# Sinks and value bias as rows of the compressed values, in an attention and mixture-of-experts layer on one core

## The chip, the cores and the metric

The kernel runs on 1 core of one Trainium2 chip. The metric is the device time of one execution in microseconds (us). Three runs of the kernel before took 1284.94, 1286.75 and 1297.5 us; the median is 1286.75 us.

## The reference

One transformer layer with adaptive layer norm, on S = 2048 tokens of width 256, in float32. Both halves have the form `x = x + gate * f(layernorm(x) * (1 + c) + s)`, where the gates, scales and shifts come from one small matrix product.

Attention, 16 heads of width 128 (a head's query is `q`):

```
q, lk, lv = h @ Wq + bq, h @ Wlk + blk, h @ Wlv + blv          # per head; rmsnorm and rotation on q and lk
entries   = softmax-weighted mean of each 16 tokens of h        # C = 128 entries
ck, cv    = rotated rmsnorm(entries @ Wk + bk), entries @ Wv + bv
attn      = softmax([q . ck (entries that end at or before the token), q . sink_k])
ctx_c     = attn[..., :C] @ cv + attn[..., C:] * sink_v
ctx_l     = softmax(q . lk over the last 129 tokens) @ lv
out       = (0.5 * (ctx_c + ctx_l)) @ Wo + bo
```

Feed-forward: a router picks 4 of 16 experts for each token (width 176 each) with weights that sum to 1, and a shared expert (width 704) with a sigmoid gate is added. All are `silu(h @ gate) * (h @ up) @ down`.

Two terms matter for the change. The last column of `attn` times `sink_v` is a vector of rank one for each head. The value bias `blv` enters `ctx_l` with weight one, since those probabilities sum to one.

## The kernel before, in words

Matrix products are made in three parts: each operand is a high part (a cast to a shorter float type, on ScalarE) and a low part (operand minus high part, on VectorE), and TensorE adds low x high, high x high and high x low.

**Attention.** The heads form 4 groups of 4 and the tokens 16 tiles of 128, so the loop has 64 steps: step u is tile `u % 16` of group `u // 16`. The loop is a software pipeline written out by hand (`run_steps`, and a `step` function for each engine). In step u TensorE scores tile u (`score`, L428), turns the probabilities of tile u-1 (`turn_probs`, L446), makes its context (`context`, L460; L480 is its last product), transposes the rotated queries and keys of tile u+1 (`turn_qk`, L421; L425 is the transpose), projects tile u+2 and multiplies the context of tile u-1 by Wo. ScalarE does casts, squares and exponentials (`exps`, L647). VectorE (its `step` is L927) begins with `inverses(u-1)` (L853), which waits for the exponentials, takes reciprocals of the sums (L860), and scales the compressed probabilities (L864 or L867). `bias`, `rotate_own`, `swap_parts`, `mean_square` and `rotate_add` for tile u+1 follow. GpSimd does three things in a step: `normalise` (L1122, the local probabilities of two heads times `inv`, released by the same semaphore `inv_ready` as VectorE's L864 or L867), `scale_k` (a power at L1126, and L1129, the keys times their inverse norm), which `turn_qk` waits for, and `factor_q` (L1134).

The compressed scores of a tile have `width(u)` = 8 (tile + 1) columns. Where they are few, the tile is `paired`: high and low parts of `cv` lie in the two halves of the 128 rows, and one product does the work of two. The sink's probability is kept by `keep_sink` (L869; the product is L872) in `sink_prob` for all tiles, and `sink_shares` makes Wo's product with the sinks and the value bias, gives `sink_out`.

**After the loop** (`ff`, from L1166) SyncE loads the router weights, the shared expert's weights `sh_raw` (2.3 MB) and constants. For all 16 tiles TensorE turns `sink_prob` and multiplies it by `sink_out` (L1341), VectorE adds the shares to `x_acc` (L1631), takes statistics (L1636) and `moments` (L109), and GpSimd the inverse deviation. VectorE normalises four groups of four tiles (`norm`, L1657 and L1662), TensorE turns them, and VectorE makes the low part (`low_h2`, L1669). Router logits, softmax and the choice of experts follow. The shared expert has 24 groups g: `up(g)` and `down(g)` on TensorE, `weigh(g)` (L1683 and L1685) on VectorE. The routing is cut into `select`, `combine`, `place`, `positions` and `tile_owners`, one behind each of the first five `weigh`, with the low parts of the shared weights (`sh_low`, L1800) between. `positions` writes `idx` (L1751), on which GpSimd's 64 indirect scatters of rows wait (L1606). When these and the last `down` are done, SyncE loads `xs_t` and then the late experts' weights (L1310, L1284), and 79 tiles of routed tokens follow; GpSimd adds each tile's rows to accumulators in memory (L1613). A last stage adds three accumulators and stores the output.

Each engine takes its instructions in the order written; all waits are on semaphores.

Of the kernel before, what the change touches and what calls it, by code (L numbers as in the profile page):

```python
# [13 lines left out]
P = 128  # L14
S = 2048
HID = 256
KH = HID // P
NH = 16
# [39 lines left out]
KC = P // 2 + P // R  # L58
# [23 lines left out]
def build(nc, d):  # L82
    with ExitStack() as ctx:
# [15 lines left out]
        sink_prob = sb("sink_prob", [P, NT, NH + 1])  # L99
# [97 lines left out]
        cv_both = put("cv_both", [P, HD], F32R)  # L197
# [9 lines left out]
        wo_raw = over("wo_raw", where["w_split"], [P, NH, HID])[:]  # L207
        sv_bias = over("sv_bias", where["w_split"] + 4 * NH * HID, [P, NH, P])[:]
# [20 lines left out]
        def little(name, shape):  # L229
# [13 lines left out]
        bmask = little("bmask", [P, C // NT + 1])  # L243
        row_on = bmask[:, C // NT:C // NT + 1]
# [10 lines left out]
        (c_in, ident_in, trig_in, wc_in, kv_in, sink_in, identb_in, wfirst_in, exp_c, c_spread, bo_zeroed, zeroed, pool_const, tables_done, wo_in, nmr_ready, xhat_ready, wc_ready, lg_summed,  # L255
# [4 lines left out]
            "c_in ident_in trig_in wc_in kv_in sink_in identb_in wfirst_in exp_c c_spread bo_zeroed zeroed pool_const tables_done wo_in nmr_ready xhat_ready wc_ready lg_summed "  # L260
# [11 lines left out]
                 "out_done acc_done sv_in sv_zeroed sv_set sv_used sink_sum")  # L272
# [17 lines left out]
        def rows_of(u):  # L290

            return P if paired(u) else max(width(u), KC)

        def paired(u):

            return width(u) < P // 2
# [17 lines left out]
        with nc.Block() as block:  # L314
            @block.sync
            def _(sp):
# [35 lines left out]
                sp.wait_ge(bo_zeroed, 1)  # L352
                load(sink_out[BIAS_ROW:BIAS_ROW + 1, :], "bo", sink_in)
# [11 lines left out]
                for e in range(3, NPRE):  # L365
                    sp.dma_start(xs[(e - 3) * 2 * P:(e - 2) * 2 * P, :].rearrange("(t p) n -> p t n", p=P), bc(pads, 1, 2)).then_inc(filled, 16)
                    sp.wait_ge(s["w_low"], e)
                    if e == 4:
                        sp.sem_clear(range(c_in.num, x_in[1].num + 1))
# [13 lines left out]
                load(blvT, "blvT", s["sv_in"])  # L383
                sp.wait_ge(s["w_staged"], 16 * NPRE)
# [3 lines left out]
            def _(pe):  # L388
# [57 lines left out]
                def turn_probs(u, parts, nxt2=True):  # L446
# [7 lines left out]
                    for c in parts:  # L454
                        lo, n = (LC, rows_of(u)) if c == 2 else (c * P, P)
# [4 lines left out]
                def context(u, nxt2=True):  # L460
                    pe.wait_ge(s["v_out"], u + 1)
# [3 lines left out]
                    n = rows_of(u)  # L465
                    ent = [probT_ent[0:n, part, :, :].rearrange("p h t -> p (h t)") for part in range(2)]
                    if paired(u):
                        cvs = [cv_both[:], None, cv_both[:]]
# [335 lines left out]
            def _(dve):  # L804
# [122 lines left out]
                def step(u, prev=True, nxt=True, nxt2=True, weights=True, outs=True):  # L927
# [12 lines left out]
                    if prev:  # L940
                        keep_sink(u - 1)
# [1020 lines left out]
```

## Time and profile before

| | |
|---|---|
| median of 3 runs | 1286.75 us |
| the profiled execution's own time | 1291.54 us |
| its span, first to last instruction | 1289.7 us |
| TensorE busy | 1174.4 us, 91% |
| VectorE busy | 955.1 us, 74% |
| ScalarE busy | 892.1 us, 69% |
| GpSimd busy | 514.8 us, 40% |
| granted TensorE clock, mean | 0.959 of full speed |
| memory read and written | 65.25 MB and 40.66 MB |

PE is TensorE, DVE is VectorE, ACT is ScalarE, POOL is GpSimd, SPq is the queue of SyncE. L867 is line 867 of the kernel before. A busy share is an average over stages; what limits a stage is read from its own window and from the chain of waits in it.

### The profile page before, as it was taken

How to read it: one execution, taken by the hardware profiler on the slowest of the kernel's cores; microseconds unless marked ns; L12 is line 12 of the kernel's file. 1: busy time of each engine (PE TensorE's matmuls, PEld its weight loads, DVE VectorE, ACT ScalarE, POOL GpSimd, SP SyncE). 2: the span in 40 equal slices, each digit the busy share in tenths (PEclk: the TensorE clock that was granted, in tenths of full speed). 3: DMA queues.
4: the chain of work that ended last, by engine and by line, in shares of the span. 5: the costliest groups of instructions: out<-in, count | busy, mean ns of one | idle time of the engine just before them, and what ended most of it. 6: DMA issues, size and time to landing. Idle time of an engine off the chain costs nothing. (4 is left out here: it accounts for less than half of the span.)

```text
span 1289.7 us, 24379 instructions
## 1 busy us (share of the span) xinstructions
PE 1174.4 (91%) x7501; PEld 1020.1 (79%) x7501; DVE 955.1 (74%) x2588; ACT 892.1 (69%) x3221; POOL 514.8 (40%) x416
## 2 busy tenths in 40 slices
PE   4979999999999999999999999988679977899990
PEld 3868888888888888888888888877357866789890
DVE  6468787877878787887878787873986557777763
ACT  3469989899998989999988989883323325444430
POOL 3124333433433333433334343430107754566661
PEclk9789999999999999999999999999799989899995
DMA  8062011111111111111110000001005457577768
GB/s 257 1 188 71 29 39 30 37 30 37 30 36 33 33 33 33 39 29 37 30 49 22 1 2 1 2 1 71 12 1 191 164 177 219 95 117 124 123 102 276
DMA packets 74031, 90.32 MB, mean 70 GB/s; under 512 B 14577, under 2 KB 66002, under 8 KB 73554
## 3 DMA queue, kind: packets, MB, share of 16 engines
q1 hardware_dynamic: 58738, 67.37, 17.0%
q0 software_dynamic: 14448, 19.31, 9.0%
q10 hardware_dynamic: 720, 2.10, 0.4%
q8 instruction: 64, 1.05, 0.3%
q14 instruction: 61, 0.50, 0.1%
HBM read 65.25 MB, written 40.66 MB: 82 GB/s over the span
## 5 line engine op out<-in xcount | busy, mean ns | idle before, releaser
L653 ACT ACTIVATE prob<-psum,nmx,rstd_q 128x256 f32<-128x256 f32 (+16 forms) x512 | 243.0, 520 | 0.0
L1122 POOL TENSOR_TENSOR prob<-prob,inv 128x512 f32<-128x512 f32 x64 | 86.8, 1356 | 285.7 <-DVE inv L860 285.7
L1126 POOL TENSOR_TENSOR rstd<-ms_eps,half_const 128x4 f32<-128x4 f32 x64 | 88.3, 1380 | 189.7 <-DVE ms_eps L818 189.7
L417 PE MATMUL psum<-w_split,h_now 128*128 128x512 f32 x384 | 159.4, 415 | 3.3 <-DVE h_now L919 3.3
L1613 POOL DMA_INDIRECT acc<-y_out,xs_t x79 | 124.6, 1578 | 84.5 <-DVE y_out L1858 78.7
L419 PE MATMUL psum<-w_split,h_now 128*128 128x512 f32 x384 | 153.8, 401 | 0.0
L418 PE MATMUL psum<-w_split,h_now 128*128 128x512 f32 x384 | 153.4, 399 | 0.0
L632 ACT ACTIVATE squares<-qk_tok 128x128 f32<-128x128 f32 x512 | 152.2, 304 | 0.7 <-DVE qk_tok L811 0.4
L477 PEld LDWEIGHTS psum<-probT,v_ring 128*128 128x128 f32 x1024 | 119.2, 191 | 16.3 <-ACT probT L675 16.3
L477 PE MATMUL psum<-probT,v_ring 128*128 128x128 f32 x1024 | 128.9, 279 | 0.2
L653 ACT ACTIVATION_READ_ACCUMULATOR prob<-psum,nmx,rstd_q 128x1 f32 x512 | 121.5, 237 | 0.0
L457 PE MATMUL psum<-ident,prob 128*128 128x128 f32 (+7 forms) x768 | 104.7, 272 | 1.6 <-DVE prob L867 1.4
L417 PE MATMUL psum<-keys,qT 128*128 128x266 f32 (+15 forms) x256 | 102.4, 400 | 0.0
L632 ACT ACTIVATION_READ_ACCUMULATOR squares<-qk_tok 128x1 f32 x512 | 99.0, 193 | 0.0
L1606 POOL DMA_INDIRECT xs<-rows,idx x64 | 69.4, 1084 | 72.0 <-DVE idx L1751 52.8
L457 PEld LDWEIGHTS psum<-ident,prob 128*128 128x128 f32 (+7 forms) x768 | 90.1, 138 | 4.3 <-DVE prob L867 1.8
L1134 POOL TENSOR_TENSOR rstd<-ms_eps,half_const 128x4 f32<-128x4 f32 x64 | 64.6, 1010 | 57.4 <-DVE ms_eps L820 57.4
L419 PEld LDWEIGHTS psum<-w_split,h_now 128*128 128x128 f32 x384 | 73.2, 191 | 17.4
L417 PEld LDWEIGHTS psum<-w_split,h_now 128*128 128x128 f32 x384 | 73.3, 191 | 15.3 <-DVE h_now L919 3.5
L418 PEld LDWEIGHTS psum<-w_split,h_now 128*128 128x128 f32 x384 | 73.9, 193 | 12.2
L675 ACT COPY probT<-psum 128x512 f32<-128x512 f32 x128 | 68.7, 589 | 20.8 <-PE psum L457 20.8
L418 PE MATMUL psum<-keys,qT 128*128 128x266 f32 (+15 forms) x256 | 80.7, 315 | 0.0
(312 smaller groups left out, 3592.5 us busy)
## 6 DMA issues: line engine op xcount, KB each, us to landing
xs<-in_pads SPq DMA_DIRECT2D x45, 273.0 KB, 3.4
xs_t<-xs SPq DMA_DIRECT2D x79, 136.5 KB, 2.6
w_stage<-in_w_groups SPq DMA_DIRECT2D x48, 96.0 KB, 1.9
acc<-in_pads SPq DMA_DIRECT2D x2, 2176.0 KB, 14.8
w_ex<-in_w_ex SPq DMA_DIRECT2D x9, 480.0 KB, 9.4
stage<-in_w_ex SPq DMA_DIRECT2D x7, 608.0 KB, 4.8
sh_raw<-in_w_sh SPq DMA_DIRECT2D x1, 2304.0 KB, 8.4
x_acc<-in_x SPq DMA_DIRECT2D x2, 1024.0 KB, 7.5
```

Of the source, the lines that this page charges most:

```text
L417: t.matmul(out, lhs[1], rhs[0], start=start, stop=free, skip_group_check=free)
L418: t.matmul(out, lhs[0], rhs[0], start=False, stop=free, skip_group_check=free)
L419: last[0] = t.matmul(out, lhs[0], rhs[1], start=False, stop=stop, skip_group_check=free)
L457: ins = t.transpose(psum[0:n, t_banks[c], h * P:(h + 1) * P], prob[:, h, lo:lo + n], ident[:])
L477: t.matmul(psum[:, V_BANK, h * P:(h + 1) * P], v_ring[:, slot_of_v(u, c), h * HD:(h + 1) * HD], probT[:, c, h, :], start=False, stop=True, ...
L632: ins = a.activation(squares[:, h, :], qk_tok[:, m, h, :], ACT.Square, accum_out=ms[:, m, h:h + 1])
L653: ins = a.activation(prob[:, h, lo + to:hi + to], psum[:, SC_BANK + h, lo:hi], ACT.Exp, bias=nmx[:, c, h:h + 1], scale=rstd_q[:, h:h + 1], ...
L675: a.copy(to.rearrange("p h t -> p (h t)"), psum[0:n, t_banks[c], :]).then_inc(s["p_ready"], 1)
L1122: g.tensor_tensor(prob[:, heads, at], prob[:, heads, at], bc(inv[:, 0, heads], 2, 2 * P), ALU.mult).then_inc(s["prob_ready"], 1)
L1126: g.tensor_tensor(rstd[:, 0, :], ms_eps[:, 0, :], half_const[:, 0:HG], ALU.pow).then_inc(s["rstd_ready"], 1)
L1606: g.indirect_dma_start(xs[:], bass.IndirectOffsetOnAxis(ap=idx[:, c:c + 1], axis=0), rows[:, i, :], None).then_inc(f["scattered"], 16)
L1613: g.indirect_dma_start(acc[i % NACC][:], bass.IndirectOffsetOnAxis(ap=xs_t[:, i % NXS, ROW - 1:ROW].bitcast(U32), axis=0), y_out[:, i % NY ...
```

## The change

**Rows of the compressed values.** The sinks' and value biases' vectors become eight rows of the compressed values, in rows that no entry needs in tiles 0 to 14; `cv_both` and the new `cv_sink` hold them for each group. Their factors are columns of `prob`: ones for the bias, set in tile 0, and for the sink one small product a tile (two in paired tiles, 0 to 5), written ahead of the scaling of the probabilities. Tile 15 needs all 128 rows and keeps the old way. `keep_sink` runs for it alone. Tile 6 is no longer paired.

```diff
-            return width(u) < P // 2
+            return width(u) <= PAIR_ROW                      # P // 2 - 2 * P // R = 48
...
+                    def own_rows(row):
+                        return flat[:, LC + row:LC + row + (HG - 1) * (LW + 1) + 1:LW + 1]
                     if tile_of(u) == 0:
-                        v.memset(ent[:, :, :, width(u):P // 2 - P // R], 0.0)
-                    if width(u) == P // 2:
-                        v.memset(prob[:, :, LC + width(u):LC + KC], 0.0)
+                        v.memset(prob[:, :, LC + width(u):LC + P // 2 - 1], 0.0)
+                        v.memset(prob[:, :, LC + P // 2 + width(u):LC + P], 0.0).then_inc(s["ones_set"], 1)
+                        dve.wait_ge(s["ones_set"], group_of(u) + 1)
+                        for row in (PAIR_ROW + HG, P // 2 + PAIR_ROW + HG, FULL_ROW):
+                            v.memset(own_rows(row), 1.0)
+                    if width(u) == PAIR_ROW + P // R:
+                        v.memset(prob[:, :, LC + width(u):LC + FULL_ROW], 0.0)
                     v.reciprocal(inv[:], sums[:]).then_inc(s["inv_ready"], 1)
                     dve.wait_ge(s["inv_ready"], u + 1)
+                    if tile_of(u) < NT - 1:
+                        for row in ((PAIR_ROW, P // 2 + PAIR_ROW) if paired(u) else (FULL_ROW + HG,)):
+                            v.tensor_tensor(own_rows(row), prob[:, :, LC - 1 + shift(u)], inv[:, 1, :], ALU.mult)
...
-                    if prev:
+                    if prev and tile_of(u - 1) == NT - 1:
                         keep_sink(u - 1)
```

Ahead of the loop GpSimd adds the masked `cv` to the loaded rows, ScalarE casts the high parts, and in step 0 VectorE and GpSimd make the low parts:

```diff
+                pool.wait_ge(s["rows_in"], 16)
+                pool.wait_ge(s["cv_on"], 1)
+                for n in (1, 0):
+                    g.tensor_tensor(sink_rows[:, n, :, :], sink_rows[:, n, :, :], bc(cv_masked[:, n, :], 1, NG), ALU.add).then_inc(s["sums_ready"], 1)
```

**In the loop.** GpSimd adds the gated output bias `bo` to `x_acc` in steps 17 to 32. In the last 14 steps VectorE takes the statistics of the tile two steps back (`keep_stats`), with the first half's moments, and GpSimd its inverse deviation. SyncE loads `sh_raw` into the place of `hT` once `h_split` reaches 64:

```diff
+                    if u - 2 >= NU - NT:
+                        keep_stats(u - 2)
...
+                sp.wait_ge(s["h_split"], NU)
+                load(sh_raw[:], "w_sh", s["sh_early"])
```

**After the loop.** Only the last tile still gets a share, statistics and the second half's moments, behind `norm(0)`. GpSimd makes the low parts of the shared weights:

```diff
+                    split_shared(pool, g, 0).then_inc(f["sh_split"], 1)
+                    pool.wait_ge(f["var2"], 1)
+                    rstd_half(1).then_inc(f["rstd2"], 1)
+                    for j in range(1, NSH):
+                        split_shared(pool, g, j).then_inc(f["sh_split"], 1)
...
                     norm(0)
+                    last_tile()
```

The routing on VectorE is one run, with `weigh` cut in two halves, and TensorE's `rank` one group earlier:

```diff
+                    select()
+                    weigh(0)
+                    first_slots()
+                    weigh_low(0)
+                    all_slots()
+                    place()
+                    weigh(1)
+                    combine()
+                    weigh_low(1)
+                    write_weights()
+                    positions()
+                    for g in range(2, NGT):
+                        weigh(g)
+                        weigh_low(g)
+                        if g == 2:
+                            shared_gates()
                         elif g == 3:
-                            positions()
-                        elif g == 4:
                             tile_owners()
```

TensorE turns the first two routed tiles ahead of the last `down`; SyncE loads eight tiles of rows once the scatters are done, then waits for `down_done`, and loads three late experts' weights ahead of `store_acc(3)`. VectorE's `evacuate(3)` moves behind the first two `h_low`:

```diff
+                        if g == NGT - 1:
+                            pe.wait_ge(f["e_ready"], 1)
+                            expert(0)
+                            expert(1)
+                            pe.wait_ge(f["su_done"], NGT - 1)
+                            turn_h(0)
+                            pe.wait_ge(f["su_done"], NGT)
+                            turn_h(1)
+                        down(g)
...
+                    sp.wait_ge(f["scattered"], 16 * NT * TOPK)
+                    for t in range(NXS):
+                        load_xs(t)
                     sp.wait_ge(f["down_done"], NGT)
-                    sp.wait_ge(f["scattered"], 16 * NT * TOPK)
-                    for t in range(4):
-                        load_xs(t)
```

## Rows read from the trace of the kernel before

**Rows 1.** Windows: start:end, length, busy of each engine, PEclk, DMA share, GB/s.

```profile
68.00:895.50 827.50, 812.88 (x5400) 709.09 (x5400) 645.85 (x1617) 728.92 (x2827) 302.62 (x253) 0.99 0.12 34
...
1056.00:1266.00 210.00, 181.73 (x1185) 165.59 (x1185) 148.34 (x576) 86.83 (x255) 124.64 (x79) 0.94 0.70 133
```

**Rows 2.** Timeline of POOL and PE: start us, us, engine, instruction, [idle before].

```profile
291.30 1.04 POOL L1129 TENSOR_TENSOR qk_rot<-qk_rot,rstd 128x512 f32<-128x512 f32 x1
292.49 0.71 PE L425 MATMUL psum<-ident,qk_rot 128*128 128x128 f32 x5
...
619.23 1.04 POOL L1129 TENSOR_TENSOR qk_rot<-qk_rot,rstd 128x512 f32<-128x512 f32 x1
620.56 1.04 PE L425 MATMUL psum<-ident,qk_rot 128*128 128x128 f32 x8
...
860.37 1.04 POOL L1129 TENSOR_TENSOR qk_rot<-qk_rot,rstd 128x512 f32<-128x512 f32 x1
861.86 1.04 PE L425 MATMUL psum<-ident,qk_rot 128*128 128x128 f32 x8
...
280.10 1.09 PE L425 MATMUL psum<-ident,qk_rot 128*128 128x128 f32 x8 [0.26 <-POOL qk_rot L1129]
```

**Rows 3.** The same of DVE and POOL, one step of the loop.

```profile
613.68 0.52 DVE L867 TENSOR_TENSOR prob<-prob,inv 128x352 f32<-128x352 f32 x1
613.72 1.38 POOL L1122 TENSOR_TENSOR prob<-prob,inv 128x512 f32<-128x512 f32 x1 [4.17 <-DVE inv L860]
...
617.40 0.16 DVE L872 TENSOR_TENSOR sink_prob<-prob,inv 128x4 f32<-128x4 f32 x1
617.47 0.16 DVE L818 TENSOR_SCALAR ms_eps<-ms 128x4 f32<-128x4 f32 x1
```

**Rows 4.** Two lines of POOL: duration ns min/median/max, first and last start.

```profile
L1129 POOL TENSOR_TENSOR qk_rot<-qk_rot,rstd x64: 1038/1040/1041, 45.1 to 860.4; 128x512 f32<-128x512 f32 x64
L1122 POOL TENSOR_TENSOR prob<-prob,inv x64: 1081/1364/1548, 83.1 to 886.4; 128x512 f32<-128x512 f32 x64
```

**Rows 5.** Timeline of POOL and DVE, before the loop and at its end.

```profile
45.15 1.04 POOL L1129 TENSOR_TENSOR qk_rot<-qk_rot,rstd 128x512 f32<-128x512 f32 x1
45.18 1.29 DVE L919 TENSOR_TENSOR h_now<-hT,h_now 128x256 fp32r<-128x256 f32 x1 [0.97 <-ACT h_now L624]
...
886.36 0.69 DVE L867 TENSOR_TENSOR prob<-prob,inv 128x512 f32<-128x512 f32 x1
886.40 1.54 POOL L1122 TENSOR_TENSOR prob<-prob,inv 128x512 f32<-128x512 f32 x1 [17.01 <-DVE inv L860]
886.97 1.00 DVE L872 TENSOR_TENSOR sink_prob<-prob,inv 128x4 f32<-128x4 f32 x1
```

**Rows 6.** Timeline of ACT and DVE, the first instructions on `consts` and of `norm`.

```profile
904.97 0.22 ACT L1498 CAST w_rt_split<-w_rt 128x34 fp32r<-128x34 f32 x1 [6.76 <-DMA consts<-in_consts]
911.06 1.66 DVE L1657 SCALAR_TENSOR_TENSOR h_tmp<-x_acc,ln_mean,ln_mod 128x256 f32<-128x256 f32 x4
```

**Rows 7.** Timeline of DVE, first and last instruction of the routing.

```profile
933.57 0.44 DVE L1693 COPY lg<-psum 128x272 f32<-128x272 f32 x1 [0.51 <-PE psum L1363]
...
964.66 0.20 DVE L1751 CAST idx<-pos_f 128x64 uint32<-128x64 f32 x1
```

**Rows 8.** Timeline of PE; then the chain of waits (start us, us, what).

```profile
1051.91 0.55 PE L1403 MATMUL psum<-w_sh,act_split 128*128 128x256 f32 x1 [2.69 <-DVE act_split L1685]
...
1053.46 2.51 DMA xs<-rows,idx
1057.84 0.42 SPq L1310
```

**Rows 9.** Timeline of DVE and PE ahead of the loop; a line of DVE as rows 4.

```profile
64.20 0.35 DVE L1082 SCALAR_TENSOR_TENSOR ck<-ck,ck_t,rows 128x128 f32<-128x128 f32 x1 [0.66 <-POOL ck_t L1158]
68.12 0.28 PE L441 MATMUL psum<-mask,ident_b 128*128 128x256 bf16 x1 [2.22 <-DVE keys L1099]
...
L857 DVE MEMSET prob<- x4: 378/378/378, 82.6 to 690.1; 128x384 f32 x4
```

More of the change, by code:

```diff
@@ L57 @@
 LC = 2 * P + 2
-KC = P // 2 + P // R
+PAIR_ROW = P // 2 - 2 * P // R
+FULL_ROW = P - P // R
 LW = LC + C
@@ L1264, in product, with split_shared, cols @@
                 return nc.tensor.matmul(out, lhs[0], rhs[1], start=False, stop=stop)
+            def split_shared(eng, e, j):
+                eng.wait_ge(f["sh_high"], 1)
+                for lo, parts, width in ((j * P, 2 * KH, P), (2 * KH * SHW + j * HID, 1, HID)):
+                    def cols(t):
+                        if parts == 1:
+                            return t[:, lo:lo + width]
+                        return t[:, 0:parts * SHW].rearrange("p (c n) -> p c n", c=parts)[:, :, lo:lo + width]
+                    ins = e.tensor_tensor(cols(w_sh[:, 1, :]), cols(sh_raw[:]), cols(w_sh[:, 0, :]).bitcast(F32), ALU.subtract)
+                return ins
             def wait_added(eng, t):
@@ L1406, in down @@
                         ins.then_inc(f["down_done"], 1)
-                    up(0)
-                    for g in range(NGT):
-                        if g + 1 < NGT:
-                            up(g + 1)
-                        if g == 1:
-                            rank()
-                        down(g)
                     e_at = {}
@@ L1472, in down_r @@
                         ins.then_inc(f["y_done"], 1)
-                    pe.wait_ge(f["e_ready"], 1)
-                    expert(0)
-                    turn_h(0)
-                    expert(1)
-                    turn_h(1)
+                    up(0)
+                    for g in range(NGT):
+                        if g + 1 < NGT:
+                            up(g + 1)
+                        if g == 0:
+                            rank()
+                        if g == NGT - 1:
[7 more added lines that the diff above has]
+                        down(g)
                     gate_up(0)
@@ L1714, in select, with first_slots, all_slots @@
                         link(v.tensor_tensor(sel[:], rep[:, :, 0:E], pr[:, :, 0:E], ALU.not_equal))
+                    def first_slots():
+                        link(v.tensor_tensor(slots[:, 1, :, 9:8 + E], sel[:, :, 1:E], sel[:, :, 0:E - 1], ALU.add))
+                        link(v.tensor_copy(slots[:, 1, :, 8:9], sel[:, :, 0:1]))
+                    def all_slots():
+                        for n, step in enumerate((2, 4, 8)):
+                            a, b = slots[:, 1 - n % 2, :, :], slots[:, n % 2, :, :]
+                            link(v.tensor_tensor(b[:, :, 8:8 + E], a[:, :, 8:8 + E], a[:, :, 8 - step:8 + E - step], ALU.add))
+                        link(v.tensor_tensor(slot_of[:], slots[:, 0, :, 8:8 + E], sel[:], ALU.mult))
                     def combine():
@@ L1865, in _ @@
                     h_low(1)
+                    evacuate(NTG - 1)
                     act_mul(0)
```

224 lines of the change are left out of this document (115 added, 109 removed).

## The prediction, made before the changed kernel ran

> **What bounds the kernel now.** I read the stage windows first [rows 1]. From 68 to 895.5 us, the 64 steps of the attention loop, TensorE is busy 813 of 827.5 us at a granted clock of 0.99: the loop is TensorE's. VectorE is busy 646 us of it and ScalarE 729, so neither is full, but a chain through both may still be close. The timeline of single steps shows how close [rows 2]. TensorE's transposes of the rotated keys (L425) need GpSimd's scaled `qk_rot` (L1129). That product ends at 292.34 and the transposes start at 292.49; 620.27 and 620.56; 861.41 and 861.86. So the chain L425, ScalarE's evacuations and exponentials, VectorE's inverses, bias and rotation, GpSimd's scaling, and L425 again is only 0.15 to 0.45 us shorter than TensorE's own work of about 12.7 us. Where it is longer, as at 280.10, TensorE idles for it.
>
> Behind the loop the chain of waits runs in VectorE, then in GpSimd. Norm starts at 911.06, 15.5 us after the block, since the sink shares and statistics come first [rows 6]. The logits are read at 933.57 and `idx` is written at 964.66 [rows 7]. Then 64 scatters take GpSimd to 1053.46, the last landing 2.51 us later, at 1055.97 [rows 8]. TensorE's last `down` of the shared expert starts at 1051.91, so both end close together, and at 1057.84 SyncE starts the late expert loads on which the 79 routed tiles wait. That stage is 210 us [rows 1] and the change leaves its body alone, so it moves as a block.
>
> **The change, part by part.**
>
> *After the loop.* Sixteen transposes, share matmuls, eight adds, sixteen statistics and two rounds of moments become one tile's. VectorE's first act, splitting the router weights, waits for three small loads; before, `consts` queued behind the 2.3 MB `sh_raw` and ScalarE started its cast at 904.97 [rows 6]. With `sh_raw` loaded in the loop (8.4 us of transfer, hidden in three steps of over 12 us while the queues are nearly idle) the third issue ends some 1.8 us into the block and a landing like the first load's 1.8 us puts norm at about 899.3: **11.8 us earlier**. The last tile is then inserted behind the first norm group: an add 0.42, statistics 0.41, moments 1.1, with gaps **+2.1**. GpSimd now makes the low parts of the shared weights: 6 pairs of products of 512 and 256 columns, from about 903 on, beside VectorE's norm instructions. They touch each other (below): **+6.7**. Logits come 3.0 earlier.
>
> *Routing.* Four `sh_low` pairs at 0.94 leave the stretch 933.6 to 964.9 (3.8), and two of the four `su` rounds that it holds (2.07 each) and the waits move behind it; with select 3.2, slots 2.3, place 2.8, combine 1.8, positions 4.0 and two interleaved weighs it runs 21.8 instead of 31.3: **9.5 earlier**. GpSimd's scatters keep their pace, so the last lands 12.5 earlier, near 1043.5. TensorE's 24 groups at 4.2 us with fewer early stalls would begin the last `down` at about 1044. But `turn_h(0)` now stands ahead of that `down` and waits for the scatters and a load (2.2), two turns take 1.0, `down` 1.5, and SyncE waits for `down_done` before the late loads. They start near 1048.2 instead of 1057.84: **9.6 earlier for all that follows**. `evacuate(3)` behind the first `h_low` makes `store_acc(3)` some 2 us later in relation; the first tiles wait longer than that for their expert's load, so it costs nothing; without that cover 2.
>
> *Before the loop.* GpSimd adds two 512-column sums at the moment when VectorE rotates `ck` (L1082 at 64.20, three and more products of two SBUF operands behind it), and TensorE waits for the keys until 68.12 [rows 9]. Each sum can hold VectorE 0.9: **+1.7** (0 to 1.9). ScalarE's two casts, SyncE's 0.5 MB load (queues idle from 30 to 68 us) and TensorE's extra matmul in tile 6 (0.24, four times, inside the lengthened step) are hidden. The memsets of tile 0 are five instead of one (0.38 [rows 9]), about 0.47 more in the chain, four times, and 0.2 more at width 56: **+2.7**.
>
> *In the loop.* `keep_sink` (L872) leaves 60 steps: its start to the next one's is 0.07 [rows 3]. `bn_stats`, 0.41 in the last 14 steps, falls into VectorE's idle 1.2 before the inverses; GpSimd's sixteen `bo` adds fall behind L1134, where it idles 4 us. New is one product of 4 elements (two in tiles 0 to 5) ahead of L867/L864. By count this is neutral. By place it is not. VectorE's L867 and GpSimd's L1122 are released by the same semaphore; VectorE starts at 613.68, GpSimd at 613.72 [rows 3]. L1122 has 512 elements, as L1129, which takes 1.04 in all 64 steps; L1122 takes 1.08 to 1.55 [rows 4], and the excess follows L867's length (0.52 and 1.38 here): GpSimd waits until VectorE has read. The reverse is seen as well [rows 5]: L919 starts 0.03 behind L1129 and takes 1.29 where it takes 0.41; and L872, started at 886.97 behind an L867 that was itself running, takes 1.00 instead of 0.155 and ends with GpSimd's L1122 at 887.94, which had waited since 886.40. So of VectorE instructions with two SBUF operands and GpSimd's products, the one 0.03 ahead goes first, and between two VectorE instructions a waiting GpSimd one gets in.
>
> The Trainium skill says the same of the mechanism ("SBUF — State Buffer", "Who interferes with whom"): a VectorE instruction with two SBUF inputs contends with a GpSimd instruction that reads SBUF, and order of issue decides who blocks. By that rule the trace agrees, with L919's 1.29 against 0.41, and the rule speaks against this change; without it the sum would be the one of the first rival below.
>
> In the changed kernel the 4-element product starts at 0, GpSimd's L1122 at 0.04, L867 would start at 0.07. GpSimd then reads first and L867 starts 0.95 later. Less 0.07 for L872, plus 0.07 in the tiles with two products, that is 0.91 more in the chain; the slack is 0.30, of which 0.05 is the wait itself [rows 2]. So 0.66 a step, sixty steps (tile 15 has no product): **+39.6**. Bounds: 0 if VectorE keeps the port between two instructions; 30 and 48 with the slack at its ends. I take 0.66, since L872 is the same instruction form against the same GpSimd product. The same mechanism gives the 6.7 of norm: each pair holds 0.91 and about 0.45, 1.36, of which one meets the last tile's moments (0.9) and five stand beside norm (6.8), less 1.0 for what meets `h`'s PSUM reads.
>
> **Sum**: 39.6 + 1.7 + 2.7 - 9.6 = +34.4. The profiled execution is 1291.54 (span 1289.7), 4.8 above the median of the three runs, 1286.75; I add to the median: **1321**.
>
> **Rivals.**
> *VectorE keeps the port* (its 4-element product and L867 run seamlessly). Against it: L872 at 886.97. For it: in all 64 steps VectorE won with the first instruction. Then the loop costs 1.7 and 1.5 and 0.9 for tile 6, and norm is free of contention, so the late loads start 9.6 + 6.7 = 16.3 earlier, and 1286.75 - 16.3 + 4.1 is 1274.6. This is the side of faster; it decides from a hand-over of under 0.04 us.
> *Hand-over free, norm still slowed*: 9.6 less 4.1: 1281.
> *Only tiles 0 to 5 are hit*, where two products stand ahead: 24 steps by 0.66, with 3.6 and less 9.6: about 1297.
> *The gain does not arrive*: `turn_h(0)` ahead of `down` costs more, or GpSimd's splits hold VectorE longer, up to 5: within the ranges.
>
> Chances: forecast 0.58, tiles 0 to 5 alone 0.08, port kept 0.20, port kept but norm slowed 0.11, others 0.03. One per cent, 12.9 us, is what a measurement here tells from no change. Slower 0.62; within 0.24 (the 1281 case, most of the tiles 0 to 5 case, a third of the port case, whose centre, -12.2, lies on the bound); faster 0.14. The forecast's own range is 1308 to 1334 (the step between 0.5 and 0.8, norm and memsets by 4); the range over cases is 1273 to 1333.
>
> **What would show it.** L867 and L864 starting about 1.0 after `inv`, not 0.04, L1122 at a flat 1.04, and TensorE idle 0.6 before L425 in 60 steps, with periods of 13.0 to 13.5. Norm's first instruction near 4 us into the block. `idx` some 57 into it instead of 69. The first late expert load some 153 us into the block instead of 162.5. If L1122 still takes 1.1 to 1.55 and L425 waits for nothing, the forecast falls, and the time is near 1275 to 1281.

## The result, and the profile after

The changed kernel takes **1329.12 us** (median of four runs, 1324.31 to 1332.23), the kernel before 1285.85 in the same comparison: a ratio of **1.0305**, 95% interval 1.0270 to 1.0339. The forecast was 1321, slower. The profiled execution of the changed kernel took 1327.74 us, its span 1326.0.

The profile's costliest groups show the change at once. They are of the kernel after; the columns are busy time and mean ns of one, then the idle time of that engine ahead of the group and what ended it.

```profile
L1166 POOL TENSOR_TENSOR prob<-prob,inv 128x512 f32<-128x512 f32 x64 | 68.7, 1073 | 260.5 <-DVE inv L882 260.5
...
L431 PE MATMUL psum<-ident,qk_rot 128*128 128x128 f32 x512 | 71.7, 284 | 24.7 <-POOL qk_rot L1173 24.7
```

L1166 is the L1122 of before, L431 the L425 of before. GpSimd's product now takes 1.07 on the mean; before it was 1.36 at the median, because it waited for VectorE [rows 4]. TensorE now idles 24.7 us ahead of the transposes of the rotated keys, in 63 steps; before it was 5.8 in five.

One step of the loop shows why. These are the timelines of VectorE and GpSimd, then of TensorE, kernel after: start us, us, engine, instruction, idle before.

```profile
647.47 0.20 DVE L882 RECIPROCAL inv<-sums 128x8 f32<-128x8 f32 x1 [1.11 <-ACT prob L662]
647.71 0.17 DVE L886 TENSOR_TENSOR prob<-prob,inv 128x4 f32<-128x4 f32 x1
647.79 1.39 DVE L892 TENSOR_TENSOR prob<-prob,inv 128x352 f32<-128x352 f32 x1
649.10 1.21 DVE L823 TENSOR_TENSOR qk_tok<-psum,bias_qk 128x1024 f32<-128x1024 f32 x1
...
647.75 1.04 POOL L1166 TENSOR_TENSOR prob<-prob,inv 128x512 f32<-128x512 f32 x1 [3.90 <-DVE inv L882]
...
654.44 0.47 PE L489 MATMUL psum<-probT_ent,cv_sink 128*128 128x512 f32 x1
655.28 0.55 PE L431 MATMUL psum<-ident,qk_rot 128*128 128x128 f32 x3 [0.36 <-POOL qk_rot L1173]
```

The order of starts is 647.71 (VectorE, 4 elements), 647.75 (GpSimd), 647.79 (VectorE's scaling L892, the L867 of before). L892 takes 1.39; the same tile's scaling took 0.52 in [rows 3], where it started 0.04 ahead of GpSimd. The 0.87 by which it is longer is spent waiting: it ends 0.39 behind GpSimd, and the bias L823 starts 1.63 behind the inverses. L431 starts 0.84 behind L489, where before the last product of the context and the next transposes were 0.31 apart. (The timeline counts 0.36 of this as idle, as it measures from the end of L489.)

The kernel has its own control. By form, groups of the scaling L892 (tiles 6 to 15) on VectorE, kernel after:

```profile
L892 DVE TENSOR_TENSOR prob<-prob,inv 128x480 f32<-128x480 f32 x4 | 6.1, 1520 | 0.0
...
L892 DVE TENSOR_TENSOR prob<-prob,inv 128x224 f32<-128x224 f32 x4 | 5.0, 1252 | 0.0
L892 DVE TENSOR_TENSOR prob<-prob,inv 128x512 f32<-128x512 f32 x4 | 2.8, 691 | 0.1
```

The widest of these, 512 columns, is the shortest: 691 ns. It is that of tile 15, the only tile without a 4-element product ahead of it.

In the paired tiles, 0 to 5, two products of 4 elements stand ahead of the scaling, and GpSimd comes between these two:

```profile
340.50 1.11 DVE L886 TENSOR_TENSOR prob<-prob,inv 128x4 f32<-128x4 f32 x2
```

The pair takes 1.11, and the scaling behind it (L889, 256 columns) its normal 0.41. So what waits is whichever VectorE instruction comes second, large or small.

**Where the time went.** I set the two traces against each other by marks. The block after the loop starts at 895.5 before and 942.46 after, both times 0.7 behind the start of the loop's last accumulation. Everything behind it is counted from there.

| mark (us) | before | after | after, against before |
|---|---|---|---|
| TensorE's first mask product of the loop (L441, now L447) | 68.12 | 70.53 | +2.4 |
| from the second set of transposes L425, now L431, to the last (62 steps) | 785.6 | 830.0 | +44.4 |
| block: norm starts | 15.6 | 4.6 | -11.0 |
| block: logits read | 38.1 | 36.5 | -1.5 |
| block: `idx` written | 69.2 | 58.1 | -11.0 |
| block: last scatter ends on GpSimd | 158.9 | 145.4 | -13.6 |
| block: last `down` of the shared expert starts | 156.4 | 152.7 | -3.8 |
| block: late expert loads start | 162.3 | 154.4 | -8.0 |
| from there to the end of the span | 231.9 | 229.2 | -2.7 |

The loop and what stands ahead of it lose 46.95, the block gives back 8.0. The last row is of the size by which this stage varies from one execution to the next ("The routed stage", below).

### The profile page after: what moved, and what is told of

It is laid out like the page before. It is cut to its first block and busy times, and to the rows that moved or that the text cites. A ratio compares the mean times of both kernels' runs of the same rounds, so it can differ in the third digit from the quotient of the medians.

```text
span 1326.0 us, 24392 instructions
## 1 busy us (share of the span) xinstructions
PE 1185.9 (89%) x7460; PEld 1014.4 (77%) x7460; DVE 1016.5 (77%) x2609; ACT 894.5 (67%) x3221; POOL 525.5 (40%) x448
## 5 line engine op out<-in xcount | busy, mean ns | idle before, releaser
L1170 POOL TENSOR_TENSOR rstd<-ms_eps,half_const 128x4 f32<-128x4 f32 x64 | 91.6, 1431 | 259.1 <-DVE ms_eps L830 259.1
L1166 POOL TENSOR_TENSOR prob<-prob,inv 128x512 f32<-128x512 f32 x64 | 68.7, 1073 | 260.5 <-DVE inv L882 260.5
L425 PE MATMUL psum<-w_split,h_now 128*128 128x512 f32 x384 | 153.8, 400 | 0.0
L662 ACT ACTIVATION_READ_ACCUMULATOR prob<-psum,nmx,rstd_q 128x1 f32 x512 | 117.2, 229 | 0.0
L463 PE MATMUL psum<-ident,prob 128*128 128x128 f32 x768 | 105.6, 274 | 2.4 <-DVE prob L892 1.6
L423 PE MATMUL psum<-keys,qT 128*128 128x266 f32 (+15 forms) x256 | 102.4, 400 | 0.0
L463 PEld LDWEIGHTS psum<-ident,prob 128*128 128x128 f32 x768 | 91.5, 142 | 5.6 <-DVE prob L892 2.3
L431 PE MATMUL psum<-ident,qk_rot 128*128 128x128 f32 x512 | 71.7, 284 | 24.7 <-POOL qk_rot L1173 24.7
L431 PEld LDWEIGHTS psum<-ident,qk_rot 128*128 128x128 f32 x512 | 56.5, 144 | 44.3 <-POOL qk_rot L1173 44.3
L1178 POOL TENSOR_TENSOR rstd<-ms_eps,half_const 128x4 f32<-128x4 f32 x64 | 64.6, 1010 | 57.2 <-DVE ms_eps L832 57.2
L425 PEld LDWEIGHTS psum<-w_split,h_now 128*128 128x128 f32 x384 | 73.2, 191 | 17.4
```

Of the source, the lines that this page charges most:

```text
L423: t.matmul(out, lhs[1], rhs[0], start=start, stop=free, skip_group_check=free)
L425: last[0] = t.matmul(out, lhs[0], rhs[1], start=False, stop=stop, skip_group_check=free)
L431: ins = t.transpose(psum[:, bank, h * P:(h + 1) * P], qk_rot[:, m, h, :], ident[:])
L463: ins = t.transpose(psum[0:n, t_banks[c], h * P:(h + 1) * P], prob[:, h, lo:lo + n], ident[:])
L662: ins = a.activation(prob[:, h, lo + to:hi + to], psum[:, SC_BANK + h, lo:hi], ACT.Exp, bias=nmx[:, c, h:h + 1], scale=rstd_q[:, h:h + 1], ...
L1166: g.tensor_tensor(prob[:, heads, at], prob[:, heads, at], bc(inv[:, 0, heads], 2, 2 * P), ALU.mult).then_inc(s["prob_ready"], 1)
```

## The experiments

**e1: GpSimd behind the scaling.** One wait of the changed kernel:

```diff
                 def normalise(u):
-                    pool.wait_ge(s["inv_ready"], u + 1)
+                    pool.wait_ge(s["ent_prob"], u + 1)
```

> The changed kernel with one wait changed: GpSimd's product on prob (L1166) waits for VectorE's scaling of the same step instead of for the inverses, so it can no longer come between the 4-element product and the scaling. Port theory (GpSimd reads between two VectorE instructions): the scaling (L892) starts 0.07 behind the 4-element product and takes 0.4 to 0.7 again instead of 1.35, the bias (L823) starts 0.7 behind the inverses instead of 1.6, the transposes of the rotated keys (L431) wait for GpSimd in few steps, periods go back from 13.3 to 12.7; 60 steps by about 0.66 are 40 us: 1285 to 1291. GpSimd's product ends some 0.2 later than before, where TensorE has about 2 us in hand. Rival (the product itself or its place in the chain costs the time, with or without GpSimd): the period stays above 13.2 and the time at 1325 or more.

Measured: **1283.54 us**, 0.9967 of before (0.9947 to 0.9986), some 46 below the changed kernel. The same tile's step, VectorE and GpSimd:

```profile
617.45 0.17 DVE L886 TENSOR_TENSOR prob<-prob,inv 128x4 f32<-128x4 f32 x1
617.53 0.52 DVE L892 TENSOR_TENSOR prob<-prob,inv 128x352 f32<-128x352 f32 x1
617.96 1.22 DVE L823 TENSOR_TENSOR qk_tok<-psum,bias_qk 128x1024 f32<-128x1024 f32 x1
...
618.13 1.04 POOL L1166 TENSOR_TENSOR prob<-prob,inv 128x512 f32<-128x512 f32 x1 [4.75 <-DVE prob L892]
```

Same instructions, same count, and L892 is back at 0.52. The 62 steps take 787.96, where the changed kernel takes 830.02 and the kernel before 785.58. So the interleaving costs **42.1 us**, and everything else that the change does in the loop 2.4. The 4-element product itself costs nothing that can be seen.

**e2: the 4-element product behind the scaling.** GpSimd is released by the inverses again; the small product follows L889/L892 and carries the signal:

```diff
-                        for row in (...): v.tensor_tensor(own_rows(row), ..., inv[:, 1, :], ALU.mult)
 ...
+                        for row in (...): ins = v.tensor_tensor(own_rows(row), ..., inv[:, 1, :], ALU.mult)
+                    ins.then_inc(s["ent_prob"], 1)
```

> The changed kernel with the 4-element product (two in tiles 0 to 5) moved behind the scaling L892/L889, where it takes over the signal to TensorE; GpSimd still waits for the inverses alone. Port theory: the scaling goes first as in the kernel before, GpSimd reads next, and now the 4-element product is the one that waits: 1.0 instead of 0.17, so the bias still starts 1.5 behind the inverses and the time stays at 1325 to 1333. Rival (what counts is that a long VectorE instruction comes first, or that two back to back VectorE instructions hold the port): the bias starts 0.8 behind the inverses and the time falls to 1286 to 1293.

Measured: **1324.82 us**, ratio 1.0289 (1.0250 to 1.0329). VectorE and GpSimd, e2; here L889 is the scaling and L892 the small product:

```profile
646.02 0.52 DVE L889 TENSOR_TENSOR prob<-prob,inv 128x352 f32<-128x352 f32 x1
646.46 1.00 DVE L892 TENSOR_TENSOR prob<-prob,inv 128x4 f32<-128x4 f32 x1
647.39 1.21 DVE L823 TENSOR_TENSOR qk_tok<-psum,bias_qk 128x1024 f32<-128x1024 f32 x1
...
646.07 1.38 POOL L1167 TENSOR_TENSOR prob<-prob,inv 128x512 f32<-128x512 f32 x1 [3.91 <-DVE inv L882]
```

Now the scaling is first and short, GpSimd waits for it, and the product of 4 elements takes 1.00. A long VectorE instruction in front does not keep GpSimd out of the place behind it. The first rival of the prediction (VectorE keeps the port between two of its instructions) falls here from the other side too. Of these two VectorE instructions one pays in either order; only where GpSimd starts behind the start of both (e1, e9) does neither.

**e3: the kernel before with one instruction moved.** `keep_sink` (L872) from its place late in the next step to the front of the scaling of its own step; nothing is added, and `keep_sink` begins with the wait that stood there.

```diff
-                    dve.wait_ge(s["inv_ready"], u + 1)
+                    keep_sink(u)
                     at = slice(LC, LC + width(u))
 ...
-                    if prev:
-                        keep_sink(u - 1)
 ...
-                keep_sink(NU - 1)
```

> The kernel before with one instruction moved and nothing else: the sink share (L872, 4 elements) stands between the inverses and the scaling L867/L864 of its own step instead of late in the next step. Port theory: the scaling starts 0.9 later, GpSimd's product takes a flat 1.04, and with a slack of 0.30 the loop gains 0.6 to 0.66 in each of 64 steps: 38 to 42 us, 1324 to 1330. By the count of instructions nothing changes: 1284 to 1290. A result between (1295 to 1305) would say that only some widths are hit.

Measured: **1335.91 us**, ratio 1.0396 (1.0362 to 1.0430), some 6 above the upper end of what I expected. The step, as above:

```profile
643.73 0.16 DVE L872 TENSOR_TENSOR sink_prob<-prob,inv 128x4 f32<-128x4 f32 x1
643.81 1.39 DVE L867 TENSOR_TENSOR prob<-prob,inv 128x352 f32<-128x352 f32 x1
...
643.77 1.04 POOL L1119 TENSOR_TENSOR prob<-prob,inv 128x512 f32<-128x512 f32 x1 [3.92 <-DVE inv L860]
```

A pure move, with the count of instructions unchanged, makes the whole loss: its 62 steps take 828.2, 42.6 more than before. Its profiled execution has a span of 1329.1, 39.4 above that of before: the block after the loop starts 44.6 later, and the routed stage, whose code is the same, takes 5.3 less. The medians differ by 48. The profiled execution is the fastest of its four (1330.95 to 1338.66); the rest between 44.6 and 48 is not explained.

**e4: the kernel before with a copy added at the same place**, so an instruction with one SBUF operand:

```diff
+        own_copy = sb("own_copy", [P, HG])
 ...
                     dve.wait_ge(s["inv_ready"], u + 1)
+                    v.tensor_copy(own_copy[:], prob[:, :, LC - 1 + shift(u)])
```

> The kernel before with one instruction added between the inverses and the scaling: a copy of 4 elements of prob to a spare tile, with one SBUF operand instead of two. If the number of SBUF operands is what lets GpSimd in, the copy costs its 0.07 alone, which the slack of 0.30 covers: 1284 to 1291, and GpSimd's product still takes 1.1 to 1.5. If any VectorE instruction ahead of the scaling gives GpSimd the start of 0.04 that it needs, GpSimd's product begins while the copy runs, takes 1.04, and the scaling waits for it: 1322 to 1330, as with two operands.

Measured: **1327.5 us**, ratio 1.0321 (1.0292 to 1.0351). The step:

```profile
642.03 0.17 DVE L863 COPY own_copy<-prob 128x4 f32<-128x4 f32 x1
642.11 1.39 DVE L869 TENSOR_TENSOR prob<-prob,inv 128x352 f32<-128x352 f32 x1
...
642.07 1.04 POOL L1124 TENSOR_TENSOR prob<-prob,inv 128x512 f32<-128x512 f32 x1 [3.93 <-DVE inv L861]
```

A copy with one operand in front does what the product with two does: it only has to occupy VectorE for the 0.08 in which GpSimd starts. The prediction gave its rule for VectorE instructions with two SBUF operands; for the one in front, the operands are beside the point. Which instructions can be the one that waits no run varies on purpose. Those with one operand in PSUM do not wait in these traces, but not all that wait have two SBUF operands (see e6).

**e9: GpSimd released by the 4-element product.** The changed kernel, with no order between the scaling and GpSimd:

```diff
                     pool.wait_ge(s["inv_ready"], u + 1)
+                    pool.wait_ge(s["own_set"], u + 1 - (u + 1) // NT)
 ...
-                            v.tensor_tensor(own_rows(row), ..., inv[:, 1, :], ALU.mult)
+                            ins = v.tensor_tensor(own_rows(row), ..., inv[:, 1, :], ALU.mult)
+                        ins.then_inc(s["own_set"], 1)
```

> The changed kernel with GpSimd's product on prob (L1166) released by the 4-element product instead of by the inverses, so some 0.15 later; it still stands free beside the scaling. If the order of start alone decides, VectorE's scaling (0.07 behind the 4-element product) starts ahead of GpSimd, takes 0.5 again, GpSimd's product takes 1.2 to 1.5 as in the kernel before, and the time is that of e1, 1281 to 1288. If the 4-element product gives the port away whenever GpSimd's product is waiting or comes soon, the scaling still takes 1.35: 1325 or more.

Measured: **1285.22 us**, ratio 0.9954 (0.9934 to 0.9974). The step:

```profile
614.19 0.17 DVE L886 TENSOR_TENSOR prob<-prob,inv 128x4 f32<-128x4 f32 x1
614.27 0.52 DVE L893 TENSOR_TENSOR prob<-prob,inv 128x352 f32<-128x352 f32 x1
...
614.50 1.19 POOL L1168 TENSOR_TENSOR prob<-prob,inv 128x512 f32<-128x512 f32 x1 [4.38 <-DVE prob L886]
```

Release came 0.27 later, not the 0.15 that I had written, and GpSimd starts 0.23 behind the scaling. It takes 1.19: it waits the 0.15 that are left of the scaling's read. The scaling takes 0.52. So whether GpSimd starts 0.04 ahead of the scaling or 0.23 behind it decides 41 to 42 us (62 steps take 788.7 here). The Trainium skill has this rule ("SBUF — State Buffer", "Who interferes with whom"): order of issue decides who blocks, not the shape of the operation. By that rule e3, e4, e9 and the kernel itself agree, 1.39 against 0.52 for the same instruction.

**e6: the low parts of the shared weights off the norm.** e1 with the first two pairs of products on VectorE ahead of the logits and GpSimd's other four behind them:

```diff
-                    split_shared(pool, g, 0).then_inc(f["sh_split"], 1)
                     pool.wait_ge(f["var2"], 1)
                     rstd_half(1).then_inc(f["rstd2"], 1)
-                    for j in range(1, NSH):
+                    pool.wait_ge(f["sh_split"], 2)
+                    for j in range(2, NSH):
 ...
+                    for j in range(2):
+                        split_shared(dve, v, j).then_inc(f["sh_split"], 1)
                     shift_logits()
```

> The kernel of e1 with the low parts of the shared weights made elsewhere: the first two of six pairs by VectorE ahead of the logits, where it idles 2.4 for TensorE, the other four by GpSimd behind these two, beside the softmax. Theory (GpSimd's pairs beside norm hold VectorE): norm's groups take 1.67 again instead of 2.2 to 4.2, norm ends 7.6 earlier, logits, idx and the late expert loads come 6 to 7.5 earlier, against up to 2.7 that GpSimd's four pairs can hold in the softmax: 1276 to 1280. Rival (norm's excess has another cause, or the end is set by TensorE's shared expert and not by the routing): 1282 to 1286.

Measured: **1277.57 us**, ratio 0.9931 (0.9905 to 0.9958); against e1's 1283.54 it is 6.0 less. Timelines of VectorE and GpSimd in the changed kernel, norm's second and third group:

```profile
955.09 4.15 DVE L1730 SCALAR_TENSOR_TENSOR rows<-h_tmp,ln_rstd,ln_mod 128x256 f32<-128x256 f32 x4
959.16 1.21 DVE L1737 TENSOR_TENSOR h<-psum,h 128x1024 fp32r<-128x1024 f32 x1
960.29 4.20 DVE L1725 SCALAR_TENSOR_TENSOR h_tmp<-x_acc,ln_mean,ln_mod 128x256 f32<-128x256 f32 x4
964.53 3.02 DVE L1730 SCALAR_TENSOR_TENSOR rows<-h_tmp,ln_rstd,ln_mod 128x256 f32<-128x256 f32 x4
...
955.33 11.15 POOL L1345 TENSOR_TENSOR w_sh<-sh_raw,w_sh 128x512 fp32r<-128x512 f32 x10
```

and in e6:

```profile
912.01 1.67 DVE L1730 SCALAR_TENSOR_TENSOR rows<-h_tmp,ln_rstd,ln_mod 128x256 f32<-128x256 f32 x4
913.60 1.22 DVE L1737 TENSOR_TENSOR h<-psum,h 128x1024 fp32r<-128x1024 f32 x1
914.74 1.67 DVE L1725 SCALAR_TENSOR_TENSOR h_tmp<-x_acc,ln_mean,ln_mod 128x256 f32<-128x256 f32 x4
916.44 1.67 DVE L1730 SCALAR_TENSOR_TENSOR rows<-h_tmp,ln_rstd,ln_mod 128x256 f32<-128x256 f32 x4
...
927.94 8.15 POOL L1345 TENSOR_TENSOR w_sh<-sh_raw,w_sh 128x512 fp32r<-128x512 f32 x8 [15.65 <-DVE w_sh L1345]
```

4.15, 4.20 and 3.02 become 1.67 each, 6.4 less in all. L1737, with one of its operands in PSUM, takes 1.21 beside GpSimd's products and 1.22 without. The other 1.2 of the gain lies in the moments of the last tile. There L118, with two SBUF operands, takes 0.96 in the changed kernel and 0.17 in e6. L120 is a product with a constant and has a single SBUF operand, and it is longer too; changed kernel, then e6:

```profile
952.33 0.58 DVE L120 TENSOR_SCALAR ln_mean<-ln_tmp 128x8 f32<-128x8 f32 x1
```

```profile
909.67 0.17 DVE L120 TENSOR_SCALAR ln_mean<-ln_tmp 128x8 f32<-128x8 f32 x1
```

GpSimd's first pair runs from 950.92 to 952.89 in the changed kernel, and L120 ends at 952.91; it takes 0.58 or 0.59 in each of the other runs with that pair in this place that were traced (e1, e2, e5, e7, e8, e9). So one SBUF operand does not make a VectorE instruction safe.

The logits come at 28.92 in the block instead of 36.49, `idx` at 51.40 instead of 58.08, the last `down` at 145.97 instead of 152.66, the late loads at 147.66 instead of 154.35: 7.6, 6.7, 6.7 and 6.7. (These figures without the change are e1's.)

**e5: `turn_h` back behind the last `down`**, from e1:

```diff
                         if g == NGT - 1:
 ...
-                            pe.wait_ge(f["su_done"], NGT - 1)
-                            turn_h(0)
-                            pe.wait_ge(f["su_done"], NGT)
-                            turn_h(1)
                         down(g)
+                    pe.wait_ge(f["su_done"], NGT)
+                    turn_h(0)
+                    turn_h(1)
```

> The kernel of e1 (changed kernel, GpSimd's product behind the scaling) with turn_h(0) and turn_h(1) moved back behind the last down of the shared expert. The prediction priced their place ahead of it at 3 us: then the last down starts 3 earlier against the end of the loop and the late expert loads too, 151.5 us into the block instead of 154.4. Theory from the trace of e1: the last down waits for the last split of act_split, which starts 0.7 behind ScalarE's cast and that behind the split of an expert's weights on VectorE; turn_h runs inside that wait, so the last down starts where it did (within 0.2) and nothing is gained.

Measured, one execution: 1285.6 us. The last `down` starts at 152.58 in the block, with e1 at 152.66: the 3 us of the prediction do not exist. But the late loads start at 155.51 instead of 154.35, 1.2 later. What differs stands in TensorE's windows around the last `down` (start:end, length, busy of each engine, then the granted clock); e5:

```profile
1049.00:1051.90 2.90, 0.21 (x2) 0.04 (x2) 2.16 (x4) 0.62 (x1) 0.00 (x0) 0.97 0.77 230
1051.90:1054.60 2.70, 2.70 (x12) 2.70 (x13) 0.40 (x1) 0.00 (x0) 0.00 (x0) 0.50 0.01 4
```

and e1, where the transposes stand in that wait:

```profile
1050.00:1052.90 2.90, 0.90 (x7) 0.43 (x6) 2.16 (x4) 1.16 (x3) 0.00 (x0) 1.00 0.86 246
1052.90:1054.50 1.60, 1.57 (x13) 1.60 (x14) 1.36 (x7) 0.00 (x0) 0.00 (x0) 1.00 0.08 23
```

In e5 TensorE stands idle for 2.69 and then runs the twelve products of `down` at a granted clock of 0.50, the 1.2 GHz level, in 2.7 us. In e1 it has turned `h` in between and runs them at 1.00, 2.4 GHz, in 1.6.

That the transposes keep the clock up does not follow. In e2 they stand in the same wait, and the clock falls all the same:

```profile
1089.30:1091.90 2.60, 0.61 (x4) 0.20 (x2) 1.86 (x4) 1.16 (x3) 0.00 (x0) 1.00 0.73 221
1091.90:1094.30 2.40, 2.36 (x12) 2.40 (x13) 1.37 (x7) 0.00 (x0) 0.00 (x0) 0.58 0.00 1
```

Over the twelve products the granted clock is, with the transposes in the wait, 1.00 (changed kernel, e1, e6, e7), 0.58 (e2) and 0.63 (e9); with nothing in it, 0.50 (kernel before, e5), 0.82 (e3) and 0.89 (e4). What decides it in a given execution the runs do not show, and the 1.2 is not shown to be the work of `turn_h`.

**e8: the split of expert 6 behind the last weighing**, from e1:

```diff
-            split_at = {6: 0, 9: 1, 12: 2, 15: 3, 18: 4, 20: 5, 22: 6}
+            split_at = {6: 0, 9: 1, 12: 2, 15: 3, 18: 4, 20: 5, 23: 6}
```

> The kernel of e1 with the split of expert 6 moved from group 22 to group 23 of the shared expert, behind VectorE's last two instructions for act_split. Theory: VectorE's wait of 2.6 for ScalarE's cast of w_ex and its own 1.5 no longer stand ahead of the last weighing, so the last down starts 2 to 3 earlier against the end of the loop and the late expert loads 1 to 3 earlier (then the landing of the scatters, 147.5 into the block, comes next). Rival: TensorE's turn_h or the scatters set it already, and nothing moves.

Measured, one execution: 1279.76 us. The last `down` starts at 150.61 in the block instead of 152.66, the late loads at 152.55 instead of 154.35. What stood ahead of it can be read in the changed kernel's VectorE:

```profile
1091.40 0.42 DVE L1865 TENSOR_TENSOR w_ex<-stage,w_ex 64x256 fp32r<-64x256 f32 x1 [2.60 <-ACT w_ex L1612]
1091.83 1.16 DVE L1866 TENSOR_TENSOR w_ex<-stage,w_ex 128x960 fp32r<-128x960 f32 x1
1092.91 0.68 DVE L1752 TENSOR_TENSOR su<-silu,psum 128x512 f32<-128x512 f32 x1
```

VectorE idles 2.60 for ScalarE's cast of an expert's weights, splits them, and only then weighs the last group (L1752), although TensorE had delivered it before. The kernel before has the same wait (2.55), so it is a gain still to be had and no effect of the change. (Of the 3.8 between the whole times of e8 and e1 only these 1.8 count: in e8's trace the loop's first mask product starts at 65.92, where e1 has 70.20, but its first transposes L431 are as early already, 46.1 against 48.7, and these stand ahead of everything that the edit touches.)

**e7: GpSimd's two sums behind the rotation of `ck`**, from e1:

```diff
                 pool.wait_ge(s["cv_on"], 1)
+                pool.wait_ge(ck_ready, 1)
```

> The kernel of e1 with GpSimd's two sums of 512 columns ahead of the loop waiting until VectorE has rotated ck. Port theory: L1131 and L1133 take 0.19 instead of 1.15 and 1.25, and TensorE's first mask product of the loop starts 2.0 earlier, near 68.2 to 68.5; part of it, up to 0.9, may come back where the sums now meet the keys' low parts L1142. Rival (the sums only fill a wait for ScalarE's casts): it starts at 70.2 as in e1.

Measured, one execution: 1284.93 us. VectorE ahead of the loop in the changed kernel, and then in e7:

```profile
64.96 1.15 DVE L1131 TENSOR_TENSOR ck_r<-ck,trig_c 128x32 f32<-128x32 f32 x1
66.04 0.18 DVE L1132 TENSOR_TENSOR ck_r<-ck,trig_c 128x32 f32<-128x32 f32 x1
66.14 1.25 DVE L1133 TENSOR_TENSOR ck_r<-ck,trig_c 128x32 f32<-128x32 f32 x1
```

```profile
64.55 0.19 DVE L1131 TENSOR_TENSOR ck_r<-ck,trig_c 128x32 f32<-128x32 f32 x1
...
67.13 1.75 DVE L1142 TENSOR_TENSOR keys<-ckT,keys 128x128 fp32r<-128x128 f32 x4 [1.45 <-ACT keys L804]
```

The rotation is free, but the sums now meet L1142, which takes 1.75 instead of e1's 0.90. TensorE's first mask product starts at 68.94 instead of 70.20: 1.3 of the 2.0 are gained.

**e10 and e11: all of it.** e10 is e6 with e7 and e8; e11 the same with e9's release instead of e1's.

> The kernel of e6 (GpSimd's product behind the scaling; low parts of the shared weights off norm) with the edits of e7 (sums behind the rotation of ck) and e8 (split of expert 6 behind the last weighing). If the gains stand beside each other: e6's 1277.6 less 1.2 (e7) and 1.8 (e8): 1274.6, range 1271 to 1278. If another wait takes the place of e8's (the landing of the scatters comes 7.3 ahead of the last down, so it should not), 1276.4.

> As e10, but GpSimd's product released by the 4-element product (e9) instead of by the scaling. GpSimd's product then waits for the read of the scaling itself, as in the kernel before, and starts 0.1 to 0.2 earlier, where TensorE has 2 in hand: the same time as e10 within 1.5, if e9 is as e1; 1314 or more if e9 is as the changed kernel.

Measured: e10 **1275.68 us**, ratio 0.9871 (0.9843 to 0.9900); e11 1276.39 us, 0.9893 (0.9865 to 0.9921). Both kernels beat the one before, by 1.1 to 1.3%, and the two releases can't be told apart. e10's late loads start at 146.09 in the block, 1.6 ahead of e6, so that the gain of e8 stands beside that of e6; of e7's 1.3 ahead of the loop 0.7 is seen (the first mask product at 69.41, in e6 at 70.13).

**The routed stage.** From the late loads to the end of the span the traces show 231.86 (before), 229.18 (after), 226.58 (e1), 229.52 (e2), 226.54 (e3), 228.57 (e4), 228.97 (e5), 225.82 (e6), 228.00 (e7), 227.13 (e8), 231.54 (e9), 228.21 (e10), 227.36 (e11). The code of that stage is the same in all. e3 and e4 have all of the old order ahead of it, and lie among the others; e1, with the new order, is 2.6 below the changed kernel and e9, with the new order too, 2.4 above it. So the 2.7 of the table is within the scatter between executions. The profiled execution of before was the slowest in this stage, 3.7 above the median of the thirteen, which is likely most of the 4.8 by which it lay above its own median.

## Why the prediction was right, and where it was off

**TensorE has 0.30 in hand in a step: held.** The growth of a step is 0.69 at the median of the 62, and the bias came 0.95 later behind the inverses (0.68 to 1.63). With 0.07 back for L872 and 0.05 more in GpSimd's first power (1.43 against 1.38), 0.93 less 0.25 is 0.68.

**GpSimd reads between the two VectorE instructions: held**, and e3 and e4 make the same loss in the old kernel. Predicted 39.6, measured 42.1 (the changed kernel against e1). The term was 2.5 short: 0.04 a step, plus one early step that grew by 1.35, in which VectorE also waited 2.55 for a load of `o_stage`, where in e1 it waited 2.10. The reason given for it was too narrow, as e4 and L120 showed: neither the small instruction in front nor every one that waits has two SBUF operands. And in the paired tiles the wait falls on the second small product and not on the scaling, at the same price.

**The periods of 13.0 to 13.5 and the flat 1.04 of L1122: held in the main** (the median of the 62 periods is 13.4, and 54 lie between 12.9 and 13.7; the others are three at a change of group, four of 13.8 to 14.7 early and at the end, and one of 12.89; median duration of the product 1042 ns). The sign named for the scaling came in another form: in the unpaired tiles it does not start 1.0 behind `inv`, but starts 0.3 behind and is 0.87 longer. TensorE's idle of 0.6 ahead of L425 is 0.53 by starts, 0.36 as the view counts it.

**Preamble +1.7: measured 2.0** (0.96 and 1.07 in L1131 and L1133; the first mask product comes 2.4 later, in e1 2.1). **Memsets and width 56, +2.7: measured 2.4**, the whole remainder of e1's loop.

**Norm 11.8 earlier, slowed by 6.7: 11.0 and 7.6.** Both a little worse, so the logits came 1.5 earlier where 3.0 was forecast. e6 gives the 7.6 alone, by taking the cause away.

**Routing 9.5 earlier: 9.5** (21.6 from the logits to `idx`, forecast 21.8).

**`turn_h(0)` ahead of `down` costs 3: wrong, and the shared expert's groups 7.9 earlier: wrong too.** These steps failed. The prediction let TensorE's groups "begin the last `down` at about 1044", 7.9 earlier, and then held this `down` back by 2.7, since `turn_h(0)` would wait for the scatters. The timeline of TensorE, kernel after, shows neither:

```profile
1092.26 0.38 PE L1488 MATMUL psum<-ident,xs_t 128*128 128x128 f32 x2
1093.64 0.44 PE L1488 MATMUL psum<-ident,xs_t 128*128 128x128 f32 x2 [1.00 <-DVE su L1752]
1095.11 0.36 PE L1475 MATMUL psum<-w_sh,act_split 128*128 128x256 f32 x1 [1.03 <-DVE act_split L1757]
```

`turn_h(0)` waits for nothing: the scatters, 13.6 earlier, do not set this `down`. It waits for VectorE's `act_split`, as before the change: in [rows 8] the 2.69 ahead of L1403 ends with `act_split` too, and the last two `down` start 4.28 apart in both kernels. So the last `down` came earlier by just as much as the groups ahead of it: 3.8, about half of the 7.9. The first `down` of the 24 starts 46.9 into the block, 1.9 later than before, though the logits come 1.5 earlier, and only from there to the last but one the groups are 5.6 shorter (101.5 against 107.1). e6 shows what these groups hang on: with the logits 7.6 earlier the whole row of them moves, and the last `down` by 6.7.

The forecast of 9.6 for the late loads came near the measured 8.0 by luck: a gain taken 4.1 too large and a cost of 2.7 that does not exist. The 8.0 itself is 3.8 of the `down`, 1.1 of its twelve products, which ran at a granted clock of 0.50 before and of 1.00 after, and 3.1 behind it, where SyncE before still waited for the last scatter and issued four loads of rows.

**The sum.** +34.4 forecast. The spans of the two profiled executions differ by 36.3, the medians by 43.3. With the measured terms, 46.95 less 8.0 is 38.9. The other 4.4 are of the size by which the routed stage varies between executions (225.8 to 231.9); the runs do not show more precisely where they come from. Adding the difference to the median and not to the profiled 1291.54 was sound: that execution was high in a stage which the change leaves alone.

## What to carry to other kernels

Where VectorE and GpSimd are released by the same event, write down which starts first, to the hundredth: a small VectorE instruction put ahead of a large one lets GpSimd in between them, and the large one then waits until GpSimd is nearly done (0.87 of its 1.04 here). In this loop, releasing GpSimd by the small instruction or by the large one takes the cost away (e9, e1). And what holds an engine at the end of a stage is read from the queue of the engine that releases it; but a wait that stands in both kernels explains no difference between them.

## What the runs showed of the hardware that I had not expected

- A copy of 4 elements with one SBUF operand lets GpSimd in ahead of the scaling as well as a product with two (e4: 1.39 for the scaling behind it, 0.17 for the copy, 1.04 for GpSimd's).
- A long VectorE instruction in front does not help what follows it: in e2 the 4 elements behind a scaling of 352 columns took 1.00.
- Of two VectorE instructions one right behind the other, it is the second that waits, even if it has 4 elements (paired tiles: 1.11 for the two, where e9 has 0.24).
- A VectorE product with a constant, of 8 elements and one SBUF operand, took 0.58 beside GpSimd's products and 0.17 without (L120); VectorE's L1737, with one operand in PSUM, took 1.21 and 1.22.
- The same twelve products of TensorE behind the same wait ran at a granted clock of 0.50 to 1.00, whether two pairs of transposes stood in the wait (1.00, and 0.58 in e2) or not (0.50 in e5, 0.89 in e4). At 0.50 they take 1.1 us longer than at 1.00.
